# Cross attention and a mixture of experts on one core: the router's products inside the attention stage, expert results stored by copy number, and the table of experts made across partitions

## The edit

1. **Router inside attention.** `xf` is allocated for the whole kernel. After `project(B - 1)`, in the place of four warm products, TensorE turns batches 0 to 6 (L470 of the new file) as soon as they are normalised, ScalarE copies them in four copies, and TensorE forms their logits (`route`, L178). Only batch 7 is left for the experts block. Logits now lie in the bank of the attention sums.
2. **Ranking.** `ones`, `earlier` and `sel` are of type float32r; POOL makes the two constants in plain float32 first and copies them. The shared expert's units 2 and 3 (L874) come behind the ranking on TensorE. VectorE runs `shared_h` 0 and 1 behind `cw`, 2 and 3 behind the slots, none inside `choose`. SP waits for them before it loads block 0, since the silu buffer shares memory with `xg`.
3. **Table.** The unused blocks are put first (`free`, two more instructions on VectorE). Each of 60 partitions compares the 32 ends with its own number (L1122), sums (L1123) and clips (L1124); one product with the constant `pack` turns and packs the owners to 15 words (L910 on TensorE, between the shared sums of batch 0 and 1). VectorE reads the words ahead of the additions of the shared sums.
4. **Results by copy.** A result's row is r * 896 + token. SP loads copy 3 of all tokens when the stores of blocks 0 to 55 have landed, copy 2 after block 56, copy 1 after 57 and copy 0 after 58, in 2, 2, 2 and 4 DMAs with 1 KB rows. VectorE adds pass by pass, eight batches to a pass; an instruction depends on the one eight before it.
5. **Start of the loop.** Block 1 is turned behind `up(0)`, block 2 behind `up(1)`; in iteration 2, `down(0)` comes first and then blocks 3 and 4 are turned (`next_rows`). From iteration 3 on the order is the old one.
6. **Weights of the copies.** The 12 instructions of `gate` move into the loop, one at the head of each of the iterations 10 to 21 on VectorE.

```diff
+        LOGITS = SUM_BANK
+        def route(pe, b):
+            for k in range(DK):
+                ins = nc.tensor.matmul(ps[0:S, LOGITS, b * E:(b + 1) * E], xf[:, k, b * S:(b + 1) * S],
+                                       gw_sb[:, k, :], start=(k == 0), stop=(k == DK - 1))
+            return ins
...
                 project(B - 1)
-                warm(4, S_BANK)
+                for c, own_batches in ((0, range(0, B // 2)), (1, range(B // 2, B - 1))):
+                    pe.wait_ge(xn_ok, own_batches.stop)
...
+                        ins.then_inc(xT_full, 1)
+                pe.wait_ge(sums_ok, B)
+                for b in range(B - 1):
+                    if b in (0, B // 2):
+                        pe.wait_ge(xf_by_act, 2 if b == 0 else 4)
+                    route(pe, b)
...
+                for n, (lo, hi, k) in enumerate(((0, B // 2, 0), (0, B // 2, 1), (B // 2, B - 1, 0), (B // 2, B - 1, 1))):
+                    act.wait_ge(xT_full, n + 1)
+                    nc.scalar.copy(xf[:, k, lo * S:hi * S], ps[:, n, 0:(hi - lo) * S]).then_inc(xf_by_act, 1)
                 roots(B - 1, B, 4)
...
-            ones = sbe("ones", [S, P])
-            earlier = sbe("earlier", [S, S])
+            ones = sbe("ones", [S, P], F32R)
+            earlier = sbe("earlier", [S, S], F32R)
...
+            def next_rows(j):
+                if j < TOPK - 2:
+                    return range(j + 1, j + 2)
+                if j == TOPK - 2:
+                    return range(j + 1, j + 3)
+                return range(j + 2, min(j + 3, NBLK))
...
-                for q in range(4):
-                    sp.wait_ge(y_sent[q], 16 * len(range(q, NBLK, 4)))
+                for r in reversed(range(TOPK)):
+                    for q in range(4):
+                        sp.wait_ge(y_sent[q], 16 * len(range(q, NBLK - r, 4)))
+                    wide = B // SHARES[r]
+                    for c in range(SHARES[r]):
+                        sp.dma_start(rows[:, r * B + c * wide:r * B + (c + 1) * wide, :],
+                                     ys[r * T + c * wide * S:r * T + (c + 1) * wide * S, :].rearrange("(b s) d -> s b d", s=S)
+                                     ).then_inc(rows_in[r][c], 16)
...
-                for u in range(2 * NSH):
+                for u in range(2):
                     shared_up(u)
...
+                    if b == 1:
+                        pe.wait_ge(owner_ok, 1)
+                        nc.tensor.matmul(ps[0:1, 6, P:P + NWORD], owner[:], pack[:], start=True, stop=True).then_inc(words_full, 1)
...
+                chained(nc.vector.tensor_scalar(free[:], ends[:, E - 1:E], -1.0, float(NBLK), ALU.mult, ALU.add))
+                chained(nc.vector.tensor_scalar(ends[:], ends[:], free[:], None, ALU.add))
...
+                chained(nc.vector.tensor_scalar(passed[:], ends[0:4 * NWORD], slot[0:4 * NWORD, 0:1], None, ALU.is_le))
+                chained(nc.vector.tensor_reduce(owner[:], passed[:], AX.X, ALU.add))
+                nc.vector.tensor_scalar(owner[:], owner[:], float(E - 1), None, ALU.min).then_inc(owner_ok, 1)
+                shared_h(2)
+                shared_h(3)
...
+                    if GATES_AT <= j < GATES_AT + 3 * TOPK:
+                        weigh_copies(j - GATES_AT)
...
+                for n, r in enumerate(reversed(range(TOPK))):
+                    for b in range(B):
+                        dve.wait_ge(rows_in[r][b * SHARES[r] // B], 16)
+                        if n:
+                            dve.wait_ge(summed, (n - 1) * B + b + 1)
+                        nc.vector.scalar_tensor_tensor(x2[:, b, :], rows[:, r * B + b, :], gate[:, b, r:r + 1],
+                                                       x2[:, b, :], ALU.mult, ALU.add).then_inc(summed, 1)
```

More of the change, by code:

```diff
@@ L9 @@
 F32 = mybir.dt.float32
+F32R = mybir.dt.float32r
 U32 = mybir.dt.uint32
@@ L75, in xattn_moe_kernel @@
     LIM = -(-T // PART)
+    SHARES = (4, 2, 2, 2)
     STEP = 32
@@ L448, in _ @@
                 project(B - 1)
-                warm(4, S_BANK)
+                for c, own_batches in ((0, range(0, B // 2)), (1, range(B // 2, B - 1))):
+                    pe.wait_ge(xn_ok, own_batches.stop)
+                    for k in range(DK):
+                        for b in own_batches:
+                            at = (b - own_batches.start) * S
+                            ins = nc.tensor.transpose(ps[:, 2 * c + k, at:at + S], normed[:, b, k * P:(k + 1) * P], ident[0:S, 0:S])
+                        ins.then_inc(xT_full, 1)
[4 more added lines that the diff above has]
+                    route(pe, b)
             @block.scalar
@@ L672, in xattn_moe_kernel @@
         y_sent = [sem(f"y_sent{q}") for q in range(4)]
-        rows_in = [sem(f"rows_in{b}") for b in range(B)]
+        rows_in = [[sem(f"rows_in{r}_{c}") for c in range(SHARES[r])] for r in range(TOPK)]
         summed = sem("summed")
@@ L847, in _ @@
                 ins.then_inc(counted, 1)
+                for u in range(2, 2 * NSH):
+                    shared_up(u)
                 pe.wait_ge(cw_ok, 1)
@@ L909, in _ @@
                         turn_h(j - 1)
-                    if j + 2 < NBLK:
-                        turn_rows(j + 2)
-                    if j >= 2:
+                    if j == TOPK - 2:
+                        down(j - 2)
+                    for n in next_rows(j):
+                        turn_rows(n)
+                    if j >= 2 and j != TOPK - 2:
                         down(j - 2)
@@ L916, in _ @@
             def _(act):
[L917 to L919 removed]
+                act.wait_ge(xT_full, 5)
+                nc.scalar.copy(xf[:, :, (B - 1) * S:B * S], ps[:, 5, 0:DK * S].rearrange("p (k s) -> p k s", k=DK)).then_inc(xf_by_act, 1)
                 act.wait_ge(lmax_ok, 1)
@@ L1088, in copy_y, with weigh_copies @@
                     nc.vector.tensor_copy(y_sb[:, j % 4, :], ps[:, Y_BANKS[j % 2], 0:D]).then_inc(y_ok, 1)
-                dve.wait_ge(table_ok, 1)
-                words = [dve.value_load(word_i[0:1, n:n + 1], min_val=0, max_val=E ** 4 - 1) for n in range(NWORD)]
+                def weigh_copies(n):
+                    r = n // 3
+                    if n % 3 == 0:
+                        chained(TT(mine[:], key[:], best[:, :, r:r + 1].to_broadcast([S, B, E]), ALU.is_equal))
+                    elif n % 3 == 1:
+                        chained(TT(mine[:], mine[:], cw[:, :, 0:E], ALU.mult))
+                    else:
+                        nc.vector.tensor_reduce(gate[:, :, r], mine[:], AX.X, ALU.add).then_inc(gates_ok, 1)
                 def results_go():
```

137 lines of the change are left out of this document (58 added, 79 removed).

## The computation

```python
# x (8, 112, 256), ctx (8, 375, 256); 16 heads of 16, keys = values = ctx
x = x + relu(attention(layernorm(x), ctx, ctx, mask) @ wo_w.T + wo_b)
xf = layernorm(x).reshape(-1, 256)                       # 896 tokens
scores = softmax(xf @ gw + gb)                           # 32 experts
keep   = top 4 of 8 groups, a group (4 experts) valued by the sum of its two best
weights, indices = top 4 experts among the kept groups   # weights are the softmax scores
y = sum over experts e: cw[:, e] * ((silu(xf @ w1[e] + b1[e]) * (xf @ w3[e] + b3[e])) @ w2[e] + b2[e])
z = silu(xf @ sw1 + sb1) * (xf @ sw3 + sb3) @ sw2 + sb2  # shared expert, 256 wide
out = x + y + z
```

## The kernel as it stood

| | |
|---|---|
| median of 3 runs | 362.15 us (361.63 to 363.35) |
| the profiled execution's own time | 361.01 us |
| its span, first to last instruction | 359.2 us |
| PE, DVE, ACT, POOL busy | 81%, 62%, 42%, 51% |
| mean granted TensorE clock | 0.914 of full speed |

### Its profile

How to read it: one execution, slowest core, us unless ns; L and a number is a source line. 1 busy time by engine, 2 the same in 40 slices (tenths; PEclk the granted TensorE clock), 3 DMA queues, 4 the chain that set the end, 5 groups by cost and what they waited for, 6 DMA issues and landing times.

```text
span 359.2 us, 7134 instructions
## 1 busy us (share of the span) xinstructions
PE 290.2 (81%) x2301; PEld 202.9 (56%) x2301; DVE 222.8 (62%) x708; ACT 150.9 (42%) x403; POOL 181.7 (51%) x188
## 2 busy tenths in 40 slices
PE   8999999999999999899898022199999999999000
PEld 3466666666666667656474011077778777776000
DVE  1678877767777778276969200065666666656097
ACT  1267666666566666515110000044545545544000
POOL 7266757565657566110027777307556555556200
PEclk9999999999999999999999555589999999999655
DMA  6795888959794900009502333385555455542495
GB/s 150 206 78 149 261 240 244 265 172 292 218 326 138 308 5 2 2 13 295 162 0 79 109 110 114 116 101 161 162 167 157 148 167 158 155 154 76 159 242 168
DMA packets 54013, 55.92 MB, mean 156 GB/s; under 512 B 18925, under 2 KB 45562, under 8 KB 53466
## 3 DMA queue, kind: packets, MB, share of 16 engines
q1 hardware_dynamic: 49610, 43.94, 45.6%
q0 software_dynamic: 4368, 11.52, 9.8%
HBM read 35.03 MB, written 20.41 MB: 154 GB/s over the span
## 4 chain that ended last, share of the span: by engine, by line
PE 29%; DVE 9%; POOL 9%; issue 4%; DMA 3%; ACT 0%; POOLq 0%; DVEq 0%; SPq 0%
PE ps L878 14%; POOL expert_rows L794 9%; PE ps L893 7%; DVE x L1119 4%; PE ps L870 3%; PE ps L887 2%; DMA b<-expert_out 1%; PE ps L816 1%; DMA expert_rows<-normed,slots 1%; DMA expert_out<-hs,to 1%; DMA xg<-expert_rows 1%; POOL expert_out L799 1%; PE ps L846 1%; PE ps L808 0%; PE ps L841 0%
## 5 line engine op out<-in xcount | busy, mean ns | idle before, releaser
L289 POOL TENSOR_SCALAR z<-z,zmax 112x375 f32<-112x375 f32 x64 | 78.7, 1241 | 52.7 <-DVE zmax L555 52.7
L799 POOL DMA_INDIRECT expert_out<-hs,to x59 | 56.6, 959 | 50.3 <-DVE hs L1088 35.2
L555 DVE CUSTOM_DVE_ANT_0 z<-ps,mask_sb 112x375 f32<-112x375 f32 x128 | 62.5, 546 | 28.8 <-PE ps L368 28.8
L483 ACT ACTIVATE pT<-ps 125x336 f32<-125x336 f32 x128 | 50.7, 448 | 38.1 <-PE ps L345 37.7
L878 PE MATMUL ps<-w,xgT 128*128 x236 | 64.1, 396 | 0.0
L345 PE MATMUL ps<-ident,z 112*125 112x112 f32 x384 | 56.6, 283 | 0.2 <-ACT pT L483 0.2
L345 PEld LDWEIGHTS ps<-ident,z 112*125 112x125 f32 x384 | 47.3, 188 | 15.4 <-ACT pT L483 7.3
L1106 DVE TENSOR_TENSOR hb<-ps,b 128x256 f32<-128x256 f32 x59 | 25.1, 425 | 49.1 <-PE ps L878 49.1
L794 POOL DMA_INDIRECT expert_rows<-normed,slots x32 | 32.4, 1014 | 35.1 <-DVE normed L1059 25.7
L878 PEld LDWEIGHTS ps<-w,xgT 128*128 128x128 f32 x236 | 43.5, 196 | 10.0 <-issue 1.8
L870 PE MATMUL ps<-ident,xg 128*128 128x128 f32 x118 | 24.0, 287 | 30.2 <-DMA xg<-expert_rows 30.2
(11 more groups left out here) (159 smaller groups left out, 348.8 us busy)
## 6 DMA issues: line engine op xcount, KB each, us to landing
xg<-expert_rows SPq DMA_DIRECT2D x59, 128.0 KB, 2.3
expert_rows<-zero SPq DMA_DIRECT2D x14, 512.0 KB, 10.0
w2s<-in_L_ffn_w SPq DMA_DIRECT2D x2, 2048.0 KB, 9.6
b<-in_L_ffn_b SPq DMA_DIRECT2D x2, 2048.0 KB, 14.1
b<-expert_out SPq DMA_DIRECT2D x8, 448.0 KB, 9.3
ctx_sb<-in_ctx SPq DMA_DIRECT2D x8, 375.0 KB
mask_sb<-in_mask_Bx1xSxS_ff SPq DMA_DIRECT2D x8, 164.1 KB, 2.4
expert_out<-hs,to POOLq DMA_INDIRECT x59, 2.8
```

Of the source, the lines that this page charges most:

```text
L289: pool.tensor_scalar(z[:, n % RING, :], z[:, n % RING, :], zmax[:, n % RING:n % RING + 1], None, ALU.subtract).then_inc(by_pool, 1)
L483: nc.scalar.activation(pT[:, n % RING, :], ps[0:KP, T_BANK + at % 2, 0:KT * S], ACT.Exp).then_inc(ring_read, 1)
L555: nc.vector.tensor_tensor_reduce(out=z[:, n % RING, :], in0=ps[0:S, S_BANK + j, 0:SK], in1=mask_sb[:, b % 2, :], scale=-1.0 if j in ACT_HE ...
L799: pool.indirect_dma_start(ys, bass.IndirectOffsetOnAxis(ap=to[:, j:j + 1], axis=0), y_sb[:, j % 4, :], None).then_inc(y_sent[j % 4], 16)
```

## Measured

The kernel now needs 2.8% less time.

| | before | after |
|---|---|---|
| median | 362.02 us (4 runs, 361.63 to 363.35) | 351.53 us (4 runs, 350.76 to 353.02) |
| profiled execution, its span | 361.01, 359.2 | 352.09, 350.3 |

The ratio is 0.9719, with a 95% interval of 0.9683 to 0.9755: faster by 10.5 us in the medians, 8.9 us between the two profiled executions. The forecast was 347.0 in a range of 342.5 to 352.5.

The account below looks back on a forecast made before the run. The prediction saw four stages with four different limits: routing, scatter, loop (TensorE) and end. Terms -2.65 - 1.4 - 1.8 + 0.4 - 2.2 - 1.0 - 6.5 = -15.15 gave 345.9 profiled, 347.0 median, range 342.5 to 352.5.

Parts of the forecast that it names:

- signs of being wrong: Early loop's clock under 1.00 for over 4 us, VectorE waiting for loads at the end, meeting point 3 us or more later.
- Rival C: In the loop, `gate` lengthens each of its 12 blocks by 0.43: 5.2 us less 0.3, total 351.9; chance 0.05.
- rival D: After the scatter, TensorE stays at the low clock; with 12 such blocks 366.2 us, slower than before; chance 0.02.
- Router: Start to logits: seven batches' logits inside attention, VectorE's constants last at 162.5 instead of 165.16; -2.65 us.
- rival E: Before the logits: meeting point later still, TensorE behind its copies, so no earlier router; +2.5, total 349.5; chance 0.05.
- Ranking: `sel` to counts read: 16 float32r instructions at the low clock, 0.15 us each, take 2.45 instead of 4.27; -1.8 us.
- Scatter: POOL's first indirect DMA calls shorten once VectorE's large table instructions and `gate` leave; -2.2 us, bounds 0 and 2.3.
- Loop: Block 3's arrival to last stores: one block less behind it, minus costs for turnings and `gate`; -1.0 us.
- that cost stays: Loop head: clock 0.50 when block 3 arrives, recovering after some 3 us of work, the same cost as before.
- just no wait: Loop head: marks land 6.5 us after issue, VectorE reaches them some 6.8 us after block 3's arrival.
- End: After the last stores: loads leave 3.8 us earlier, 32 additions at 0.40, outputs +0.2; -6.5 us, bounds -4.5 and -8.
- Rival B: The end is bound by DMA, early loads competing with the last three stores; +2, total 349.0; chance 0.12.

## Review

### Why the prediction was right in its range, and where it was off

- **The stages and their limits** were right: each edit changed the stage it was laid to, and no stage lengthened by more than a microsecond. But two of the three things that the prediction itself named as signs of being wrong came true: the clock of the early loop was under 1.00 for more than 4 us (4.7), and the end shows VectorE waiting for loads (1.06 us beyond the first landing). Rival C fell (0.4 us and not 5.2), and so did rival D: the clock came back.
- **Router** (-2.65, measured -2.41) and **`shared_h`** (-1.4, -1.16): right, with VectorE's constants last, as worked out. The meeting point came 1.1 us later; rival E fell.
- **Ranking** (-1.8, -0.78): the mechanism was right, half the instructions after a pause at half the clock. The step that failed is the 0.15 us a product, taken from a weight load of another kind; it was 0.22, and at the full clock the stretch takes 1.97. The bound of 4.27 that stood beside it was the nearer end.
- **Scatter** (-2.2, -2.14): right, and the experiments show the cause for two-input instructions. The rule that was weighed there (the Trainium skill, page "SBUF — State Buffer", section "Who interferes with whom": two-input instructions don't stall the writing of descriptors, marked as inferred) does not hold here, with a call of 1.95 beside 0.94; its other half, that reductions never contend, does. The prediction left out that the same section of the Trainium skill has an instruction with two SBUF inputs contend with a GpSimd instruction that reads SBUF. The calls take their row numbers from there, but no run here tells whether it is that reading which waits.
- **Loop** (-1.0, +0.78 with the load of block 3): block 3's bias addition did come 1.04 us earlier; by block 4 it was gone (6.36 against 6.38). The failed step is "that cost stays": the low clock lasted 4.7 us behind the block's arrival instead of 3.3, and at full clock the gain at block 4 is 1.8. How long it lasts is in part chance: 4.3 to 6.2 us in four profiles of the same code. A second step was "just no wait" for the marks: it held in the changed kernel, and with the clock at 1.00 VectorE waited 0.75 and 1.00 us. The 0.3 for `gate` measured 0.4, and another 0.3 of the loop is not explained.
- **End** (-6.5, -3.66): the count of additions and their 0.40 us were right, and hold exactly when the bytes are halved. Too small were the first landing (4.0 us, measured 4.94), the additions (12.8, measured 14.42 with 1.06 us of waits in it) and the outputs (+0.2, measured +0.64). Rival B named the traffic and priced it at 2; it costs 3.6 in the stage, 2.3 in the medians. The prediction asked whether the last byte would come in time, and VectorE was stopped for 1.06 us in all by loads that did not; it did not ask what ten loads in flight do to the first piece and to the last stores.
- **The time**: 351.53 lies 4.5 us above the forecast and 1 us inside the range, but outside the 343 to 350 that its main case gave. Between the two profiles the miss is 6.25, more than the 5.5 that the range allows, so that it is luck that the medians lie inside; the profiled execution of before lay 1.1 us under its median, that of after 0.6 over its own, which is the difference.

### What to carry to other kernels

When a load is moved ahead of the last stores so as to start a chain of work earlier, price the first piece, not the last: a smaller first piece landed 1.7 us sooner here, though the time did not show it. And count what the loads in flight do to the stores that the later loads wait for. When an edit leaves TensorE with a pause, read the granted clock of the next stretch on the critical path before costing its instructions; fewer instructions at half the clock were worth 0.8 us where 2.3 were to be had. A reordering at the head of a loop gains only up to the next thing that was already waiting there, here the low clock, and behind it a load of small pieces and the block queued behind that. And compare several profiles before explaining a microsecond at such a place: with one loop head it took 8.2 to 9.7 us.

### What was not expected of the hardware

- The clock fell to 0.50 at about 162.9, while TensorE was recorded as busy: it came behind 2.9 us of products of 32 columns and two pauses of 0.3 and 0.4 us. In the kernel before, 3.3 us of the same products directly ahead of the shared ones were followed by a clock of 1.00.
- A store by indirect DMA that lands in 2.4 us alone took up to 7.8 us beside the loads of the results; with half their bytes 4.7, and with the same bytes in smaller loads 5.0.
- At the low clock a float32r product of 32 columns took 0.22 us, at the full clock 0.91/8 = 0.11.
